# Eight-core recurrent layer with a mixture-of-experts gate: the first stage's side work dealt out chunk by chunk, three columns of the first matmul among the gathers, GpSimd two blocks ahead

## The diff under test

All times of the side work in the first stage are now tables by chunk number (0 to 63). Transposes of a coming tile go two at a time behind a chunk's projections, and so does one of the eight output transposes; sums, scaled copies (in halves) and the sort (in nine parts, its one-hots compared in bfloat16) are spread likewise. The two weights that are transposed arrive in halves, go through three PSUM banks and are copied by VectorE and ScalarE in turn; the second tile's x is loaded after half of the output gate's weight. ScalarE takes the router and value copies over from VectorE. The last tile's output is transposed behind the first slot of the gathering stretch, which now holds three columns of the first matmul; the second slice of W1 is loaded row block by row block as gathered blocks come free. In the last stage GpSimd prepares blocks n+2 after it has scattered block n, and gathers for n+3.

```diff
-W1BANKS = [0, 1, 2, 3, 4, 7]
+W1BANKS = [0, 1, 2, 7, 3, 4]
+FC = 3
...
+BEGIN = ["T0", "R0", "C", "F", "W", "V0", "O"]
+SUMS_FROM = {2: 3, 3: 11, 4: 16, 5: 23, 6: 28, 7: 35}
+PE_AT = {q: [] for q in range(NT * KC)}
+SUMS_AT = {1: [(1, 0), (1, 1)], 2: [(1, 2), (1, 3)]}
+STAT_AT, ROOT_AT, XR_AT, XN_AT = {2: 1}, {3: 1}, {3: [(1, 0)], 4: [(1, 1)]}, {6: (1, 0), 7: (1, 1)}
+PE_AT[5] += [("T", 1, 0), ("T", 1, 1)]
+PE_AT[6] += [("T", 1, 2), ("T", 1, 3), ("T", 1, 4)]
+PE_AT[7] += [("T", 1, 5), ("T", 1, 6), ("T", 1, 7)]
+PE_AT[9].append(("R", 1))
+for _t, _q in SUMS_FROM.items():
+    for _i in range(4):
+        SUMS_AT.setdefault(_q + _i, []).append((_t, _i))
+        PE_AT[_q + 7 + _i] += [("T", _t, 2 * _i), ("T", _t, 2 * _i + 1)]
+    STAT_AT[_q + 3], ROOT_AT[_q + 4] = _t, _t
+    XR_AT[_q + 5], XR_AT[_q + 6] = [(_t, 0)], [(_t, 1)]
+    XN_AT[_q + 7], XN_AT[_q + 8] = (_t, 0), (_t, 1)
+    PE_AT[_q + 12].append(("R", _t))
+for _t in range(1, NT):
+    PE_AT[8 * _t - 1].append(("V", _t))
+PE_AT[50].append(("S", 1))
+PE_AT[57].append(("S", 2))
+PE_AT[62].append(("S", 3))
+SORT_AT = {48: 1, 51: 2, 52: 3, 53: 4, 54: 5, 55: 6, 58: 7, 59: 8, 63: 9}
...
+                store_xn(0)
+                sy.wait_ge(d_wo[0], 16)
                 load_x(1)
...
+                sy.wait_ge(d_wo[1], 16)
+                load_x(2)
+                for q in range(NT * KC):
+                    if q in XN_AT and XN_AT[q][1] == 1:
+                        t = XN_AT[q][0]
+                        store_xn(t)
+                        if t + 2 < NT:
+                            load_x(t + 2)
+                    if q >= KC and q % KC == 4:
+                        store_y(q // KC - 1, 0)
+                    if q > KC and q % KC == 0:
+                        store_y(q // KC - 2, 1)
+                store_y(NT - 2, 1)
+                store_y(NT - 1, 0)
+                store_y(NT - 1, 1)
...
+                def load_rows(s, k):
+                    g.dma_start(
+                        out=w1k[s % 2][k][:, :].rearrange("p (e i) -> p e i", e=E),
+                        in_=w1[:, k * 128:(k + 1) * 128, s * ES:(s + 1) * ES].rearrange("e p i -> p e i"),
+                    ).then_inc(d_w1[s % 2], 16)
                 def load_w1(s):
                     for k in range(KC):
-                        g.dma_start(
-                            out=w1k[s % 2][k][:, :].rearrange("p (e i) -> p e i", e=E),
-                            in_=w1[:, k * 128:(k + 1) * 128, s * ES:(s + 1) * ES].rearrange("e p i -> p e i"),
-                        ).then_inc(d_w1[s % 2], 16)
+                        load_rows(s, k)
...
-                    if n == 4 * KC + 4:
-                        last = TR["T7"] + 7
+                    if n == 47:
+                        last = TR["T", NT - 1, KC - 1]
                         g.wait_ge(tr_R[last % 2], nth(last, 2))
                         g.wait_ge(d_xn, 16 * NT)
                         load_w1(0)
-                    if n >= 5 * KC + KC and n < 5 * KC + KC + XG:
-                        gather(n - 6 * KC)
-                for b in range(XG, NBK):
+                    if n >= 59:
+                        gather(2 * (n - 59))
+                        gather(2 * (n - 59) + 1)
+                for b in range(10, NBK):
                     gather(b)
-                for s in range(1, SL):
-                    if s == 1:
-                        last = NTR - 1
-                        g.wait_ge(tr_R[last % 2], nth(last, 2))
-                    else:
-                        last = g_of(s - 2, CH - 1, NSLOT - 1)
-                        g.wait_ge(w_R[last % NWB], nth(last, NWB))
+                load_rows(1, 6)
+                load_rows(1, 7)
+                for k in (3, 4, 5, 0, 1, 2):
+                    b = NBK - XG + (2 * k + XG - (NBK - XG) % XG) % XG + 1
+                    last = TR["G", b, 1]
+                    g.wait_ge(tr_R[last % 2], nth(last, 2))
+                    load_rows(1, k)
+                for s in range(2, SL):
+                    last = g_of(s - 2, CH - 1, NSLOT - 1)
+                    g.wait_ge(w_R[last % NWB], nth(last, NWB))
                     load_w1(s)
...
+                unit(0)
+                unit(1)
                 for n in range(NB):
-                    unit(n)
-                    if n >= 1:
-                        scatter(n - 1)
-                        if n + 2 < NB:
-                            gather_unit(n + 2)
-                scatter(NB - 1)
+                    scatter(n)
+                    if n + 3 < NB:
+                        gather_unit(n + 3)
+                    if n + 2 < NB:
+                        unit(n + 2)
                 g.wait_ge(d_out[0], 16 * (NB // 2))
...
                 def do_wT(step, nat, landed):
-                    te.wait_ge(landed, 16)
-                    for k in range(KC):
-                        for h in range(2):
-                            n = TR[step] + 2 * k + h
-                            fill_tr(n)
-                            for q in range(4):
-                                j = 4 * h + q
-                                ins = te.transpose(tr[n % 2][:, q * 128:(q + 1) * 128],
+                    for h in range(2):
+                        te.wait_ge(landed[h], 16)
+                        for k in range(KC):
+                            n = (16 if step == "O" else 0) + KC * h + k
+                            if n >= 3:
+                                te.wait_ge(wt_F[n % 3], n // 3)
+                            for i in range(4):
+                                j = 4 * h + i
+                                ins = te.transpose(wt[n % 3][:, i * 128:(i + 1) * 128],
                                                    nat[:, j * D + k * 128:j * D + (k + 1) * 128], ident_bf[:, :])
-                            ins.then_inc(tr_R[n % 2], 1)
+                            ins.then_inc(wt_R[n % 3], 1)
...
+                def do_Y(t, i):
+                    h, sub = i // 4, i % 4
+                    te.wait_ge(v_y, KC * t + 4 * (h + 1))
+                    n = TR["Y", t, i]
+                    fill_tr(n)
+                    for j in range(4):
+                        c = 4 * h + j
+                        ins = te.transpose(tr[n % 2][:, j * 128:(j + 1) * 128],
+                                           yfm[t % 2][:, c * TT + sub * 128:c * TT + (sub + 1) * 128], ident_bf[:, :])
+                    ins.then_inc(tr_R[n % 2], 1)
...
+                def do_chunk(q):
+                    t, c = q // KC, q % KC
+                    for which, wT in ((0, wfT), (1, woT)):
+                        g_ = 2 * q + which
+                        if g_ >= 3:
+                            te.wait_ge(pj_F[g_ % 3], g_ // 3)
+                        for k in range(KC):
+                            ins = te.matmul(pj[g_ % 3][:, :], wT[:, k * D + c * 128:k * D + (c + 1) * 128],
+                                            xrT[t % 4][:, k * TT:(k + 1) * TT], start=(k == 0), stop=(k == KC - 1))
+                        ins.then_inc(pj_R[g_ % 3], 1)
+                    if c == 0:
+                        te.wait_ge(vl_F, VL["V", t] + 1)
+                    if q >= 2:
+                        te.wait_ge(vb_F[q % 2], q // 2)
+                    te.matmul(vb[q % 2][:, :], sel_bf[:, c * 128:(c + 1) * 128], vs_bf[t % 2][:, :],
+                              start=True, stop=True).then_inc(vb_R[q % 2], 1)
+                    if t > 0:
+                        do_Y(t - 1, c)
+                    for what in PE_AT[q]:
+                        if what[0] == "T":
+                            do_T(what[1], what[2])
+                        elif what[0] == "R":
+                            do_R(what[1])
+                        elif what[0] == "V":
+                            do_V(what[1])
+                        else:
+                            do_S(what[1])
...
+                for k in range(KC):
+                    do_T(0, k)
+                do_R(0)
+                do_C()
+                do_wT("F", wf_nat, d_wf)
+                do_W()
+                do_V(0)
+                do_wT("O", wow_nat, d_wo)
+                for n in range(29, 32):
+                    te.wait_ge(wt_F[n % 3], nth(n, 3))
...
+                for h in range(SB):
+                    do_G(0, h)
+                te.wait_ge(d_w1[0], 128)
+                for j in range(NSLOT):
+                    emptied_tr(TR["G", SB * j + SB - 1, 1])
+                    for i in range(max(FC, SB)):
+                        if i < FC:
+                            first(0, i, j)
+                        if i < SB and j + 1 < NSLOT:
+                            do_G(j + 1, i)
+                    if j == 0:
+                        for i in range(KC):
+                            do_Y(NT - 1, i)
+                for c in range(FC, IC):
+                    if c % CH == 0:
+                        te.wait_ge(d_w1[c // CH % 2], 128 * (c // CH // 2 + 1))
+                    for j in range(NSLOT):
```

(156 more changed lines are left out.)

534 lines of the change are left out of this document (174 added, 360 removed).

## The program it belongs to

```python
def reference(x, norm_w, w_forget, w_input, w_output, W_router, W1, b1, Wo, bo, gamma, beta):
    xn = layernorm(x, eps=1e-5)
    # recurrent branch
    xr = rmsnorm(xn, eps=1e-6) * norm_w
    f = maximum(sigmoid(xr @ w_forget.T), 0.9)
    v = xr @ w_input.T
    o = sigmoid(xr @ w_output.T)
    #   per head of 128 x 128: h = f*h + (1-f)*v ; y = o * h.sum(-1)
    s = xn + y
    # expert branch: one of 4 experts per row, by argmax
    e = argmax(xn @ W_router)
    inter = gelu(xn @ W1[e] + b1[e])
    g = silu(layernorm(inter @ Wo + bo + xn, eps=1e-12) * gamma + beta)
    return x + s * g
```

## Baseline

| What | us |
|---|---|
| Median of 3 runs (1671.24 to 1674.07) | 1672.48 |
| The profiled execution's own time | 1674.19 |
| Its span, on its slowest core (the fastest: 1648.6) | 1672.6 |
| Busy: TensorE / VectorE / ScalarE / GpSimd | 1430.6 / 545.9 / 635.0 / 428.8 |
| TensorE busy from 220 to 300 us (granted clock 0.83) | 61.34 of 80 |
| TensorE busy from 300 to 380 us (granted clock 0.79) | 55.79 of 80 |
| TensorE busy from 500 to 560 us (granted clock 0.70) | 36.53 of 60 |
| TensorE busy from 600 to 800 us (granted clock 1.00) | 200.00 of 200 |
| Last copy of the output gate's transposed weight begins (VectorE) | 90.39 |
| Product of the first stage's last chunk begins (VectorE) | 505.50 |
| Second matmul begins (TensorE) | 1164.14 |
| GpSimd's two sums for a block of the last stage, mean | 2.145 and 2.129 |

### One profiled run, no edit

The page is one execution under the profiler, slowest core; times in us unless marked ns, Lnnn a source line. Parts: engine busy times, 40 slices in busy tenths (PEclk is TensorE's granted clock), DMA queues, the critical chain, the costliest instruction groups (busy, mean ns, idle before and its releaser), DMA issues.

```text
span 1672.6 us, 28253 instructions; the slowest of 8 cores (1648.6 to 1672.6 us)
## 1 busy us (share of the span) xinstructions
PE 1430.6 (86%) x8148; PEld 757.8 (45%) x8148; DVE 545.9 (33%) x897; ACT 635.0 (38%) x1021; POOL 428.8 (26%) x384
## 2 busy tenths in 40 slices
PE   1388877868785799999999999999989999999960
PEld 1234333424333456666666666665434444444420
DVE  2366564666662200000000000000045455555556
ACT  5345485423333444444444444443022222222222
POOL 1010110122322411010110101001146566666663
PEclk9998787789896899999999999999999999999985
DMA  9814204081213686865949497493965466546332
GB/s 210 194 35 117 64 38 143 34 116 37 70 57 95 110 117 126 137 107 108 131 96 154 87 192 107 97 166 101 231 234 174 154 214 214 179 149 214 114 113 76
DMA packets 109000, 213.72 MB, mean 128 GB/s; under 512 B 6200, under 2 KB 71872, under 8 KB 106816
## 3 DMA queue, kind: packets, MB, share of 16 engines
q0 software_dynamic: 59872, 109.60, 34.7%
q1 hardware_dynamic: 48992, 102.31, 19.4%
HBM read 193.02 MB, written 67.11 MB: 156 GB/s over the span
## 4 chain that ended last, share of the span: by engine, by line
PE 53%; DVE 12%; POOL 10%; issue 7%; ACT 5%; DMA 5%; DVEq 5%; another core or an unknown queue 1%; ACTq 1%; POOLq 0%; SPq 0%
PE bank L654 35%; PE bank L571 9%; DMA xu<-x,idx_u 4%; PE bank L668 3%; POOL xnb L434 3%; DVE zv L1155 2%; POOL out L439 2%; ACT junk L725 2%; POOL xnu L425 2%; POOL yu L426 1%; DVE s_sb L873 1%; POOL xu L427 1%; DVE uts L1130 1%; DVE yv L1126 1%
## 5 line engine op out<-in xcount | busy, mean ns | idle before, releaser
L654 PE MATMUL bank<-xT,w 128*128 128x384 bf16 x3584 | 590.3, 328 | 1.2 <-issue 0.4
L654 PEld LDWEIGHTS bank<-xT,w 128*128 x3584 | 352.1, 98 | 235.5 <-issue 7.3
L706 ACT ACTIVATE st<-bank,b1sel 128x384 f32 x448 | 260.9, 582 | 333.5 <-PE bank L654 329.4
L1126 DVE TENSOR_TENSOR yv<-bank,xnb 128x512 f32<-128x512 f32 x64 | 41.2, 686 | 799.9 <-PE bank L668 631.9
L668 PE MATMUL bank<-wo_sb,itB 128*128 128x512 bf16 x1024 | 228.4, 382 | 5.7 <-DMA wo_sb<-wo 5.7
L668 PE MATMUL bank<-wo_sb,itA 128*128 128x512 bf16 x1024 | 225.7, 379 | 2.3 <-issue 1.9
L371 POOL TENSOR_SCALAR f_sb<-f_sb 128x512 f32<-128x512 f32 x64 | 54.0, 843 | 419.5 <-ACT f_sb L759 419.3
L668 PEld LDWEIGHTS bank<-wo_sb,itB 128*128 128x128 bf16 x1024 | 100.6, 98 | 128.7 <-issue 9.5
L668 PEld LDWEIGHTS bank<-wo_sb,itA 128*128 128x128 bf16 x1024 | 100.1, 98 | 123.4 <-issue 3.1
L387 POOL DMA_DIRECT2D w<-w x64 | 47.6, 778 | 404.3 <-PE bank L654 385.7
L808 ACT ACT_TABLE_LOAD x32 | 41.1, 1283 | 262.7 <-DVEq L1136 262.7
(11 more groups left out here) (161 smaller groups left out, 1138.6 us busy)
## 6 DMA issues: line engine op xcount, KB each, us to landing
w<-w POOLq DMA_DIRECT2D x64, 512.0 KB, 24.5
inter<-st SPq DMA_DIRECT2D x32, 1024.0 KB, 14.5
itA<-inter SPq DMA_DIRECT2D x8, 2048.0 KB, 10.3
itB<-inter SPq DMA_DIRECT2D x7, 2048.0 KB
x_a<-x SPq DMA_DIRECT2D x4, 2048.0 KB, 13.7
x_b<-x SPq DMA_DIRECT2D x4, 2048.0 KB, 16.4
xnr<-xn SPq DMA_DIRECT2D x8, 1024.0 KB, 7.8
ysr<-ytm SPq DMA_DIRECT2D x8, 1024.0 KB
```

Source lines behind the costliest of these rows:

```text
L654: ins = te.matmul(bank[W1BANKS[n % NWB]][:, 0:SW], w1k[s % 2][k][:, bass.ds(v, 128)], xT[:, (j * KC + k) * SW:(j * KC + k + 1) * SW], star ...
L706: ins = sc.activation(st[c % NR][:, bass.ds(v, SW)], bank[W1BANKS[n % NWB]][:, 0:SW], AF.Gelu, bias=b1sel[:, j * IC + c:j * IC + c + 1])
L1126: v.tensor_tensor(yv[b][:, half * TT:(half + 1) * TT], bank[2 * (n % 4) + half][:, :], xnb[b][:, half * TT:(half + 1) * TT], OP.add)
```

## Expected

Side work in lumps, not TensorE, was taken to bound the first stage, and a serial VectorE-GpSimd loop to keep the last stage's lag. Savings of 85 + 27 + 42 = 154 us gave 1522 us, range 1482 to 1570.

## Measured

The edit saved 5.3% of the run time.

The changed kernel takes 1587.16 us (median); its time over that of the kernel before, run beside it, is 0.9474 (95% interval 0.9442 to 0.9505). That is 86 us less than the 1673.28 us of the kernel before (which has a fourth execution, of 1676.41 us, beside the three of the first table), and outside the range of 1482 to 1570 us. One of the four executions of the changed kernel (1713.7 us) ran in a slower state that stretches the cores of one die: the medians here count such executions, the ratios and intervals do not. The profiled execution spans 1583.7 us on its slowest core, 88.9 us less than the 1672.6 us before.

A forecast was written before the change was run, and what follows sets the result against it.

The forecast's parts named there:

- First term: First stage: side work dealt evenly and an earlier start end it near 420 us instead of 506, some 85 us less.
- The pace: First stage: 5.3 us a chunk with side work dealt evenly, against 6.5 us before; 340 us for the stage.
- The start: First stage: starts near 80 us instead of about 90, because the second x no longer competes with the weights.
- Second term: Gathering stretch: three interleaved columns take 36 us from the unbroken matmul, stretch grows from 89 to 98 us; net 27 us.
- the way in which the kernel would come out slower: Transpose banks make TensorE wait for ScalarE each chunk, late second weight slice stalls matmul: near 1685 us; slower, chance 0.02.
- Third term: Last stage: shorter VectorE-GpSimd loop removes 38 us of lag, plus some 6 us of TensorE's stalls; entered as 42 us.
- working two blocks ahead: Last stage: takes GpSimd's 4.3 us of sums out of the 13.63 us serial loop, removing 38 us.
- The 6 us of TensorE's own stalls: Last stage: some 6 us of TensorE's stalls would go, beside the 38 us of lag.
- the forecast of 10 us a block: Last stage: the VectorE-GpSimd loop falls from 13.63 to about 10 us once GpSimd's sums leave it.

## Looking back

### Why the prediction was right in part and wrong in part

**The main cause: the first stage's side work, dealt out chunk by chunk.** The first stage ends 91 us earlier (505.4 to 414.3 us), and the whole kernel gains 86 us (1673.28 to 1587.16). From the first projection to the last product it takes 349 instead of 411 us. With sums, transposes and output transposes put back into lumps, and all else of the change kept, the kernel took 1626.98 us and the stage ended at 461.8 us. By the ratios to the kernel before, measured beside each (0.9757 and 0.9474), that is 47 us more; all differences between runs below are taken in this way, by which the changed kernel stands at 1582 us. So dealing out is shown to be worth more than half of the gain. It works in two ways: TensorE's idle time in the chunks was 51 us dealt and 77 us in lumps, and its mean granted clock 0.95 and 0.90 (0.86 before the change), so that the same matmuls kept it busy for 299 and 322 us.

**First term, the first stage: about 85 us forecast, 91 measured; right in its size, in part by luck.** The stage was to be shorter because TensorE would no longer wait for lumps of side work, and that is shown. But the forecast spoke of idle time alone. It gave the stage 340 us, which at the old 331 us of busy time would leave some 9 us idle (an estimate from the two figures); the stage took 349 us with 51 us idle, and it came out near the forecast because the higher clock, which the forecast does not name, took 32 us off the busy time. Of the waits it added up, 34.9 us for normalized tiles and 33.3 us for value copies, the second went, but 26.3 us of the first lie before any projection and stayed. The pace was forecast at 5.3 us a chunk and came to 5.46 ((414.3 - 64.9) / 64). The start was forecast near 80 us and came at 64.86. The reason given for it, that the second tile's x no longer competes with the weights, was wrong: with that load put back at once the kernel took 1581.0 us, a ratio of 0.9473 against 0.9474, and the first projection began at 66.73 us. By the traces, 20 of the 30 us of earlier start (94.92 to 64.86) are the output gate's weight landing earlier, with 11.28 MB moved until then in place of 16.90 MB, and 10 us are less work behind its landing. What was left out are the loads of the third and fourth tiles' x and a store; no run put them back, so the cause of the earlier landing is argued and not shown. Some 14 of the 91 us are neither the lumps' 47 nor the start's 30 and were not tried apart.

**Second term, the gathering stretch: 27 us forecast, 3 measured.** The term was 36 us of matmuls moved in among the gathers, less 9 us by which the stretch would grow. The length was nearly right: 102 us from the last product to the end of the last slot (516.3), where 98 were forecast and 90 taken before. The step that failed is that the unbroken matmul would then simply follow. The three interleaved columns end together and fill all three store buffers, so the fourth had to wait for a store that took 28.25 us to land, and TensorE idled 19.9 us. A fourth buffer alone took that wait away and gave 4 us, less than the intervals can tell from nothing, since TensorE then waited 13.5 us for the second slice of W1. That second wait had been named, as part of the way in which the kernel would come out slower, and not put into the sum. With one column in place of three the kernel took 1602.33 us, so the interleaving is still worth about 21 us.

**Third term, the last stage: 42 us forecast, 5 us lost.** The reading of the trace was right: the matmul ends some 38 us before the last addition, and a serial loop between VectorE and GpSimd, as long as TensorE's work on a block, keeps it so. The step that failed is that working two blocks ahead takes GpSimd's sums out of the loop. It was taken from the name of the change and the shape of the new loop; the order of instructions it yields is the old one, for all of the last 193. The undisturbed step stayed (13.64 and 13.71 us), the lag too (38 and 41 us). Of the 5 us, 1.6 lie between the first matmul and the first addition and 3.0 between the first addition and the last. The 6 us of TensorE's own stalls stayed as well: its wait for the second matmul's weights was 5.74 us before and 7.43 after.

With the sum that the addition needs really moved ahead of the gathers the kernel took 1571.1 us, 12 us less, at 12.71 us a block where rows came in time. So the loop is a limit, and the forecast of 10 us a block for it was too low as well: VectorE's last operation of the normalization then overlapped GpSimd's sum and took 4.00 us instead of 1.28. Yet 12.71 us would already be less than TensorE's 13.8 us a block; what mostly kept the gain small, by the trace, is that five blocks waited 5.0 to 12.8 us for gathered rows, each some 21 us after two 2 MB loads of the second matmul's input were issued, so that the mean was 13.57 us against 13.87. At 12.71 throughout, the 31 steps of the stage would have taken 27 us less (an estimate; no run took these waits away). With both sums ahead of the scatter it took 1623.91 us, because each sum then waited for gathers issued just before it.

**The sum.** 154 us were forecast and 89 came between the two profiled executions (86 by the medians). By the traces, 47 us are missing in the last stage and 24 in the gathering stretch, and 6 came on top in the first stage. (The last stage's parts, 38 and 6, add up to 44 and went in as 42, and 1672.5 less 154 is 1518.5 and not 1522; neither matters here.) What was named as the way to a slower kernel, transposes that make TensorE wait for ScalarE in each chunk, is small: 13.0 us in 18 waits over the whole stage, against 18.2 in 21 before.

What stays open is whether the last addition can be brought to the end of the matmul, and whether the loads of the second matmul's input are what makes some gathers land late; no run here settled either.

### What to carry to other kernels

When a change reorders an engine's work by rewriting a loop, write out the first dozen instructions of the old and the new loop before giving it a gain: the same list can come from both. Work that feeds several engines is worth dealing out in small pieces between the matmuls, and the gain is to be read twice, as idle time and as granted clock. Before a wait is counted as removed, look for the next transfer that lands at nearly the same time.

### What the runs showed of the hardware

VectorE's `zv` operation of 128 x 1024 with two SBUF inputs took 1.28 us alone and 4.00 us when GpSimd's sum of 2.15 us started 0.76 us into it, ending 1.10 us after it; against both sums in a row (4.2 us) it took 6.06 us. The other way round is in these runs too: in the run with both sums ahead of the scatter, VectorE operations that had begun 0.19 and 0.85 us earlier kept their 1.30 and 1.28 us, and GpSimd's sums took 3.11 and 2.44 us. So which of the two is held up is not settled by the order of the records' starts, and no run here shows what settles it. The additions that read a PSUM bank and one SBUF tile kept their 0.69 us (0.678 to 0.693 us in all runs), also beside a GpSimd sum.
